# Two chained recurrences solved by sweeps: gates made further ahead, slopes from earlier squares, a late round in halves, another opening and another end

### Which function is being tuned?

```python
# first layer, over 512 steps of 256 values
xw = x @ Wx + b0
h = tanh(xw_t + h @ Wh)          # h starts as cond
z = x + hs
# second layer, over the same steps
gate = sigmoid(h @ Wh1.T + z_t @ Wz1.T + b1)
h = tanh(h * (1 - alpha) + gate * z_t)
out = z + hs
```

### What does the change do?

The weights of the recurrence come in a transfer of their own ahead of x's second part, and the warming burst has 6 matmuls in place of 8. LAG is 6 in place of 5; the gates are opened two steps ahead of the step that uses them, and their product with z is taken behind the mix of the step before. The slopes take the squares of the states one step earlier (the first one that of round 1's last state), and each is multiplied in behind the next step's mix. The gate banks are wiped and seeded one by one. In round 4, steps 2 to 7 mix and tanh in halves of 128 rows, in the two banks of the first layer's sums. The final comparison is made of differences: ScalarE sums rectified differences and squares per partition, and TensorE adds eight columns of one value. The repair loop is written as loops rather than unrolled.

```diff
-BURST = 8
+BURST = 6
 DMA_INC = 16
 TILE = 64
 L0_STEPS = SWEEPS * STEPS
-LAG = 5
+LAG = 6
...
+EXCESS_PARTS = [0, 1], [2, 3], list(range(4, 4 + PIECES))
+EXCESS = 4 + PIECES
+X_AHEAD = [(t + 3) % STEPS for t in range(-LEAD, -1)] + [(1 - LEAD) % STEPS, (2 - LEAD) % STEPS]
...
-            sp.dma_start(second_sb[:, :], second).then_inc(second_loaded, DMA_INC)
+            sp.dma_start(wh_flat[:, :], wh).then_inc(wh_loaded, DMA_INC)
             sp.dma_start(third_sb[:, :], third).then_inc(third_loaded, DMA_INC)
+            sp.dma_start(fourth_sb[:, :], fourth).then_inc(fourth_loaded, DMA_INC)
...
-            pe.wait_ge(second_loaded, DMA_INC)
-            multiply_x_ahead(0)
+            pe.wait_ge(wh_loaded, DMA_INC)
             for t in range(1 - LEAD, L0_STEPS):
                 recur0(t)
-                i = t + LEAD
+                if t == 1 - LEAD:
+                    pe.wait_ge(third_loaded, DMA_INC)
+                    multiply_x(sum0(t + 1), (t + 1) % STEPS)
+                i = t + LEAD - 1
                 if i < len(X_AHEAD):
-                    if i == 2:
-                        pe.wait_ge(third_loaded, DMA_INC)
+                    if i == 1:
+                        pe.wait_ge(fourth_loaded, DMA_INC)
                     multiply_x_ahead(i)
                 if t == 1:
-                    pe.wait_ge(xw_ready, len(X_AHEAD) + 2)
-                    for p in range(PIECES):
-                        wiped_bank = fill(gates_bank[p][:, 0:PIECE * NC * CHUNKS])
-                    wiped_bank.then_inc(wiped, 1)
-                since = t - (LAG - 3)
+                    wipe(0, 6)
+                if t == 2:
+                    wipe(1, 7)
+                if t == 3:
+                    wipe(2, 8)
+                    wipe(3, 8)
+                since = t - (LAG - 4)
...
                 if t == 27:
                     final_z(0, [1])
                 if t == 28:
-                    final_h(0)
+                    final_h(0, [0])
                 if t == 29:
+                    final_h(0, [1])
                     final_z(1, [0])
                 if t == 30:
                     final_z(1, [1])
-                if t == 31:
-                    final_h(1)
+            final_h(1)
...
-                if n == ROUNDS:
-                    pe.wait_ge(checked, 1)
-                    for i in range(2):
-                        count_flags(agree0[:, i].rearrange("p c r -> p (c r)"), start=i == 0)
-            pe.wait_ge(checked, 2)
-            for i in range(2):
-                count_flags(agree1[:, i].rearrange("p c r -> p (c r)"))
-            for p in range(PIECES):
-                pe.wait_ge(checked, 3 + p)
-                for i in range(2):
-                    done = count_flags(flat(agree_gates[:, i], p))
+            for columns, part in enumerate(EXCESS_PARTS):
+                pe.wait_ge(weighed, columns + 1)
+                for column in part:
+                    done = add_excess(column, start=column == 0, stop=column == EXCESS - 1)
             done.then_inc(counted, 1)
...
+            def late_step1(k):
+                for c in range(NC):
+                    act.wait_ge(mixed_ready, NC + h1_done(4, k, c))
+                    nc.scalar.activation(state1(4, k)[:, c, :], acc0[c][:, 0:CHUNKS], ACT.Tanh).then_inc(h1_ready, 1)
+            def square_last():
+                nc.scalar.activation(squares[:, 0], state1(SLOPED - 1, STEPS - 1), ACT.Square).then_inc(squared, 1)
             def square(k):
                 act.wait_ge(h1_ready, h1_done(SLOPED, k))
-                nc.scalar.activation(squares[:, k % 2], state1(SLOPED, k), ACT.Square).then_inc(squared, 1)
+                nc.scalar.activation(squares[:, (k + 1) % 2], state1(SLOPED, k), ACT.Square).then_inc(squared, 1)
...
+            def weigh_stretches(layer):
+                act.wait_ge(apart_made, 1 if layer == 0 else 3)
+                for i, sign in enumerate((1.0, -1.0)):
+                    weighed_i = nc.scalar.activation(unused[:, 2 * layer + i, :, 1:CHUNKS], (apart1 if layer else apart)[:, :, 1:CHUNKS], ACT.Relu,
+                                                     bias=limits[:, 0:1], scale=sign, accum_out=excess[:, 2 * layer + i:2 * layer + i + 1])
+                weighed_i.then_inc(weighed, 1)
+            def weigh_gates(p):
+                act.wait_ge(apart_made, (2, 4, 5, 6)[p])
+                nc.scalar.activation(unused_gates[:, p, :], apart_gates[:, p, :], ACT.Square, accum_out=square_sums[:, p:p + 1]).then_inc(summed_squares, 1)
...
                 since = t - LAG
                 if 0 <= since < 3 * STEPS:
                     n, k = since // STEPS + 1, since % STEPS
+                    step1(n, k)
                     if n == SLOPED and k > 0:
                         square(k - 1)
-                    step1(n, k)
-                    if n == SLOPED and k == STEPS - 1:
-                        square(k)
-                    if k % PIECE == 1:
-                        seed1(n, k // PIECE)
-                since = t - (LAG - 1)
-                if 0 <= since < 3 * STEPS and since % PIECE == 0:
+                    if n == SLOPED and k == 0:
+                        square_last()
+                since = t - (LAG - 2)
+                if 0 <= since < 3 * STEPS:
                     n, p = since // STEPS + 1, since % STEPS // PIECE
-                    if n == 1:
-                        keep(p)
-                    gate_in_place(n, p)
-                if t == 27:
+                    if since % PIECE == 0:
+                        if n == 1:
+                            keep(p)
+                        gate_in_place(n, p)
+                    else:
+                        seed1(n, p)
+                if t == 28:
                     keep(0, last=True)
-                if t == 28:
+                if t == 29:
                     gate_in_place(4, 0)
-                if t == 29:
+                if t == 30:
                     step1(4, 0)
-                if t == 30:
+                    keep(1, last=True)
+                if t == 31:
                     step1(4, 1)
-                    keep(1, last=True)
             gate_in_place(4, 1)
-            step1(4, 2)
+            late_step1(2)
...
+            weigh_gates(0)
             open_gate(ROUNDS + 1, 3, after=True)
-            act.wait_ge(act_told, 1)
-            act.sem_inc(act_told, -1)
+            weigh_stretches(1)
+            for p in range(1, PIECES):
+                weigh_gates(p)
+            act.wait_ge(summed_squares, PIECES)
+            nc.scalar.activation(excess[:, 4:EXCESS], square_sums[:, :], ACT.Relu, bias=limits[:, 1:2]).then_inc(weighed, 1)
...
+            def mix_late(k):
+                for c in range(NC):
+                    dve.wait_ge(h1_ready, h1_done(4, k - 1, c))
+                    if c == 0:
+                        dve.wait_ge(gated_ready, job(4, k // PIECE))
+                    nc.vector.scalar_tensor_tensor(acc0[c][:, 0:CHUNKS], before1(4, k)[:, c, :], leak[:, c:c + 1], ring(4, k // PIECE)[:, k % PIECE, c, :],
+                                                   ALU.mult, ALU.add).then_inc(mixed_ready, 1)
...
+            def gates_apart(p):
+                dve.wait_ge(gate_ready, job(ROUNDS + 1, p))
+                nc.vector.tensor_tensor(apart_gates[:, p, :], flat(gate, p), flat(gate_after, p), ALU.subtract).then_inc(apart_made, 1)
...
+                if since == -1:
+                    gate_z(1, 0)
                 if since == 0:
                     dve.wait_ge(begun, 2)
                     dve.sem_inc(starts_ready, NC)
                 if since >= 0:
                     n, k = since // STEPS + 1, since % STEPS
-                    if k % PIECE == 0:
-                        gate_z(n, k // PIECE)
                     mix(n, k)
-                    if n == SLOPED:
+                    behind = since + 1
+                    if behind % PIECE == 0 and behind < 3 * STEPS:
+                        gate_z(behind // STEPS + 1, behind % STEPS // PIECE)
+                    if n == SLOPED and k > 0:
+                        add_slope(k - 1)
+                    if n == SLOPED and k == STEPS - 1:
                         add_slope(k)
-                        if k == STEPS - 1:
-                            dve.wait_ge(newton, STEPS)
-                            slope_starts(n)
+                        dve.wait_ge(newton, STEPS)
+                        slope_starts(n)
                     elif n > SLOPED and k == 2:
                         slope_starts(n)
                     if k == STEPS - 1:
                         next_starts(n)
+                        if n == 3:
+                            gate_z(4, 0)
             n = 4
+            mix(n, 1)
             for k in range(2, STEPS):
                 if k % PIECE == 0:
                     gate_z(n, k // PIECE)
-                mix(n, k)
+                if k == 2:
+                    dve.wait_ge(h0_known, h0_done(L0_STEPS - 1))
+                mix_late(k)
```

(129 more changed lines are left out.)

31 lines of the change are left out of this document (15 added, 16 removed).

### Where does the old version spend its time?

The page is one execution under the profiler, slowest core; times in us unless marked ns, Lnnn a source line. Parts: engine busy times, 40 slices in busy tenths (PEclk is TensorE's granted clock), DMA queues, the critical chain, the costliest instruction groups (busy, mean ns, idle before and its releaser), DMA issues.

```text
span 112.9 us, 3675 instructions; the slowest of 8 cores (111.9 to 112.9 us)
## 1 busy us (share of the span) xinstructions
PE 80.2 (71%) x1412; PEld 62.7 (56%) x1412; DVE 70.1 (62%) x301; ACT 56.1 (50%) x228; POOL 15.7 (14%) x39
## 2 busy tenths in 40 slices
PE   5999999777653457753777784688766868778900
PEld 2499988556533446643665673686655646565300
DVE  0138754556564644548665745358999999999410
ACT  5031257655444244352554644346897979783000
POOL 2000244223331111111333240000000000000000
PEclk9999999999999975599999999999999999999985
DMA  3970000000000000000000000000000000022000
GB/s 80 251 227 7 6 0 6 3 0 6 0 3 0 6 0 0 6 0 0 0 6 0 6 6 0 0 6 0 3 0 6 0 3 0 6 91 95 0 12 0
DMA packets 1460, 2.36 MB, mean 21 GB/s; under 512 B 160, under 2 KB 800, under 8 KB 1440
## 3 DMA queue, kind: packets, MB, share of 16 engines
q1 hardware_dynamic: 1440, 2.10, 6.5%
HBM read 1.58 MB, written 0.52 MB: 19 GB/s over the span
## 4 chain that ended last, share of the span: by engine, by line
DVE 42%; ACT 23%; PE 20%; issue 9%; POOL 0%; ACTq 0%; DVEq 0%; POOLq 0%
DVE mixed L591 12%; DVE mixed L610 9%; ACT h L421 7%; PE gates_bank L243 6%; DVE mixed L581 6%; PE acc L243 6%; ACT gates_bank L437 4%; ACT gates_bank L453 4%; DVE gated L600 4%; PE acc L295 3%; PE acc L298 3%; DVE slopes L616 3%; DVE moves L634 2%; ACT pre L445 2%; ACT h L426 2%
## 5 line engine op out<-in xcount | busy, mean ns | idle before, releaser
L243 PE MATMUL gates_bank<-h,w1h_sb 128*64 128x128 f32 x512 | 36.5, 282 | 10.3 <-ACT h L426 4.9
L243 PEld LDWEIGHTS gates_bank<-h,w1h_sb 128*64 128x64 f32 x512 | 28.3, 140 | 15.1 <-ACT h L426 10.0
L243 PE MATMUL acc<-h,second_sb 128*64 128x64 f32 x528 | 23.8, 235 | 12.6 <-DVE acc L570 8.3
L243 PEld LDWEIGHTS acc<-h,second_sb 128*64 128x64 f32 x528 | 19.5, 145 | 18.7 <-issue 10.1
L421 ACT ACTIVATE h<-mixed 128x128 f32<-128x128 f32 x32 | 8.9, 278 | 28.4 <-DVE mixed L591 28.4
L591 DVE SCALAR_TENSOR_TENSOR mixed<-h,leak,mixed 128x64 f32<-128x64 f32 x64 | 15.4, 285 | 4.5 <-ACT h L421 2.7
L610 DVE SCALAR_TENSOR_TENSOR mixed<-h,leak,gated 128x64 f32<-128x64 f32 x64 | 15.3, 285 | 0.3 <-ACT h L426 0.2
L426 ACT ACTIVATE h<-mixed 128x64 f32<-128x64 f32 x64 | 13.1, 224 | 3.7 <-DVE mixed L610 3.1
L581 DVE TENSOR_TENSOR mixed<-gates_bank,z 128x256 f32<-128x256 f32 x16 | 6.9, 429 | 11.2 <-ACT gates_bank L437 11.1
L570 DVE COPY acc<-xw 128x128 f32<-128x128 f32 x36 | 10.4, 289 | 2.8 <-ACT h L411 2.3
L411 ACT ACTIVATE h<-acc 128x128 f32<-128x128 f32 x31 | 8.5, 275 | 5.0 <-PE acc L243 4.8
(11 more groups left out here) (64 smaller groups left out, 65.1 us busy)
## 6 DMA issues: line engine op xcount, KB each, us to landing
first_sb<-first_dram SPq DMA_DIRECT2D x1, 388.0 KB, 3.1
second_sb<-second_dram SPq DMA_DIRECT2D x1, 384.0 KB, 5.1
out_dram<-out_cols SPq DMA_DIRECT2D x3, 128.0 KB, 2.0
third_sb<-third_dram SPq DMA_DIRECT2D x1, 256.0 KB, 5.8
w1z_sb<-w1z_dram SPq DMA_DIRECT2D x1, 256.0 KB, 6.2
w1h_sb<-w1h_dram SPq DMA_DIRECT2D x1, 256.0 KB, 6.3
out_dram<-out_cols SPq DMA_DIRECT2D x2, 64.0 KB, 1.6
```

The source lines that it names most:

```text
L243: done = nc.tensor.matmul(out_rows[TILE * i:TILE * (i + 1)], w[:, c, o * P + TILE * i:o * P + TILE * (i + 1)], rows, start=start, stop=Fal ...
```

### How fast was the old version?

| | |
|---|---|
| median of 3 runs | 114.76 us (114.75 to 115.27) |
| the profiled execution | 114.73 us |
| its span (slowest core) | 112.9 us |
| PE busy | 80.2 us, 71% |
| DVE busy | 70.1 us, 62% |
| ACT busy | 56.1 us, 50% |
| chain that ended last | DVE 42%, ACT 23%, PE 20%, issue 9% |
| first_sb, second_sb from issue to landing | 388.0 KB in 3.1 us, 384.0 KB in 5.1 us |

### What happened to the run time?

Change in run time: -15.0%.

The kernel after takes 97.66 us (median of 4 runs, 97.12 to 98.13) against 114.88 us for the kernel before beside it (4 runs, 114.75 to 115.27): a ratio of 0.8495, 95% interval 0.8444 to 0.8546. The profiled execution's span fell from 112.9 to 95.9 us.

What follows compares the result with a forecast made beforehand. The prediction took a chain between in-order engines as the bound; -9.4 (rounds 1 to 3) + 0.5 (start) - 1.5 (round 4) - 1.8 (end) = -12.2 against 114.76, about 102.3, put at 101.5 for the clock; range 97 to 105.5 us.

Steps and rivals of the forecast that it cites:

- What bounds the stretch: Between 18 and 62 us no engine is full; a chain between in-order engines bounds, with 0.77 us square waits in round 2.
- The sizes of rounds 1 to 3: Rounds 1 to 3: 13.4 to about 10.6, 19.6 to 14 and 11.0 to 10 us, -9.4 us together.
- three windows of 44.0 us: Stretches at 18 to 31, 31 to 51 and 51 to 62 us, 13.40, 19.60 and 11.00 us long, used as base.
- Why a square taken from the state before: Round 2: the slope's square is taken from one step earlier and put behind the mix; no separate size given.
- Lag: At the start: the extra step of lag costs +1.2 us, partly given back by the earlier weights.
- The opening: At the start: earlier weights give back about 0.7 us, as the awaited DMA brings 256 in place of 384 KB.
- The wait of 1.25 us: In the opening: the first recurrence was said to wait 1.25 us for a DMA.
- Round 4: Round 4: halves shorten mix and tanh by 0.1 us on gated steps, 0.25 on others; first gates come earlier: -1.5 us.
- The end: Final comparison: counting matmuls (3.61 us) and the 0.41 us reduction go, ScalarE work and six one-column matmuls come: about -1.8 us.
- An undipped clock: Round 2: an undipped TensorE clock could give another microsecond, beyond the sum.

### Why was the prediction right, and where it was too small?

Lengths of rounds are counted from the first tanh of a round to that of the next, as medians of the cores in one profiled execution.

The main cause of the gain is that two waits left the chains of rounds 1 to 3, which became 15.25 us shorter, and each is shown by a run of its own. In round 2 of the kernel before, VectorE waited in each step for a square that ScalarE made only behind the next first-layer tanh, multiplied the slopes by it, and then seeded that layer's sums and mixed: a ring through three engines, 20.68 us for eight steps. With nothing changed in that kernel but the slope's product moved behind the next step's mix, it took 107.85 us against 115.33 and round 2 took 13.22 us. With the slopes put back into the kernel after, it took 107.21 us in place of 97.66 and round 2 19.70. The second wait is that for the gates in every second step. With gates one step ahead put back into the kernel after, it took 107.94 us in place of 97.66, and round 1 took 12.71 us, as in the kernel before, in place of 8.84.

The two gains don't simply add up. Round 2 became 9.56 us shorter: the slope's place gave 7.46 by itself, with the squares of one step earlier it was 0.41 longer again (13.22 to 13.63 us), and the gates gave 2.51 on top of the new slopes (13.63 to 11.12). Under the old slopes the same gates gave only 0.98 (20.68 to 19.70).

The prediction named both waits, forecast 101.5 us and gave a range from 97 to 105.5; 97.66 lies only 0.66 us inside its edge. The mechanism held, the sizes were too small, and the width of the range rather than the sum covered the result. The sum has a slip besides: 114.76 - 12.2 is 102.6 and not 102.3.

Point by point:

- What bounds the stretch. I said that no engine was full and that a chain of in-order engines ruled, with the waits for squares and for gates in it. That held, as above. I took a wait of 0.77 us for every step of round 2; the waits went from 0.75 to 1.43, 8.2 us for the eight in the kernel before, and the list of after has none. The Trainium skill, "Perfetto Trace Analysis", section "Identifying the Most-Contended Engine", says to optimize the engine with the highest occupancy first, and for TensorE to go by FLOP utilization and the busy share of its weight loads and not by that of its matmuls; by those shares VectorE with 62% stands ahead of TensorE with 56%. The trace agrees in part: the waits that were removed stood on VectorE, but its work hardly fell (70.1 to 65.7 us busy). What the same page says in "Optimization Strategy", to find the semaphore that a gap waits for and let that dependency start sooner, is what the change did; the trace agrees, by the waits for squares just given.
- The sizes of rounds 1 to 3 were the terms that were wrong: I put their gain at 9.4 us in sum and it was 15.25. Some 4.4 us of the gap are in the lengths after and 1.4 in those before, as I measured against three windows of 44.0 us where the three rounds take 45.4. For round 1 I had a floor of 1.16 us a step, a recurrence of 0.60 and half a gate product of 0.56, and 0.14 for losses: 10.6 us. In the chain of waits the half product holds TensorE only 0.44 us, which makes 1.06 a step with the recurrence's 0.62, and the loss didn't come: seven steps took 7.44 us, and the round 8.84. For round 2 I had 1.4 us a step as VectorE's work, 0.2 for losses and 1.2 for the new starts: 14 us. Seven steps took 8.34 us, 1.19 each, and the last, with the new starts, 2.76: 11.1 in all. VectorE's rows overlap, as a mix that began at 33.88 us behind a COPY of 0.29 that had begun at 33.67, so that lengths of rows summed up are too long there as well. For round 3 I had 10 us and it took 10.22; here only the base was short, 11.00 in place of 12.04 us.
- Why a square taken from the state before. I took it and the new place as one step. In the kernel before, the place alone was enough; with the earlier squares added it took 108.58 us, no less.
- Lag. I took 1.2 us for the extra step. From the end of the lead (t = -1) to round 1's first tanh it became 0.78 us longer (7.61 to 8.39). The kernel with the lag but with gates one step ahead shows that the lag shortens no round by itself: its rounds took 12.71, 13.63 and 13.14 us.
- The opening. I expected 0.7 us from a smaller transfer. The median core gained 0.43 us up to t = -1; the slowest lost 1.2 (12.49 to 13.72), because its first product began at 5.11 us in place of 4.52, when its transfer had landed, and its first five groups of products ran at 1.07 to 1.12 us in place of 0.64 to 0.69 (8.61 us from the first product to t = -1 in place of 7.97). I hadn't asked what a shorter burst does when data come late. The wait of 1.25 us that I gave to the first recurrence was that of a product of x ahead of it. Over all traced kernels, ten of 32 cores had four to six such slow groups behind 6 warming matmuls, and none of 32 more than two behind 8.
- Round 4. I said -1.5; on the slowest core it was 13.11 to 11.73, -1.38. With its last six steps whole again it took 12.27, so the halves hold 0.54 and the rest came from elsewhere; that the first gates' earlier place gave it is argued, not shown.
- The end. I said -1.8; from round 8's first tanh to the check's last operation it was 10.86 before and 9.48 after, and from there to the end of the span 5.1 and 4.1: -2.4 in all. The second part I hadn't counted. The repair loop's code became shorter and one hand-over of semaphores went; which of these gave the microsecond stays open.

An undipped clock was to give up to a microsecond in round 2. The granted clock did go from 0.80 over round 2 before to 1.00 in after's. It was more effect than cause: with the slope's place alone moved it was 0.98 over round 2, and in the kernel before it fell behind a stretch in which TensorE stood waiting for more than half of the time (busy 2.22 of 4.93 us). There, two steps of the round at a clock of 1.00 took 4.93 us (32.80 to 37.73), the next two, at 0.90, 4.96, and two at 0.50 took 5.18, so the dip was worth some 0.3 us over these six steps. Where TensorE is the bottleneck it is worth more: with the slopes put back into the kernel after, the first four steps of round 3 took 5.20 to 5.48 us on the six cores with a clock of 0.62 to 0.67, and 3.83 on the two with 1.00.

### What carries over to other kernels?

When several in-order engines share a loop, look in each iteration for the operation that waits for something made in another engine's next iteration, and put it behind the work that the others wait for; one operation moved gave 7.5 us here, of 17 in all. Make what a step uses far enough ahead that no engine's queue has it next to its use, but check that the lead and not the lag brings the gain, and expect that one such wait hides the other. Take a floor from how long work holds its engine in the chain, not from the lengths of single rows, as rows of one engine overlap: half a gate product has a row of 0.64 us and held TensorE 0.44. And look at a low clock only where TensorE is the bottleneck: two steps at half the clock cost 0.25 us in round 2 of the kernel before, while four at 0.64 cost 1.5 us in a round that TensorE bounds.

### What did the runs show of the hardware?

The first groups of sixteen matmuls took 1.12 us on some cores and 0.69 on others, in one execution. In the kernel before, with 8 warming matmuls, the first group was at 1.12 on three cores of eight; in the kernel after, with 6, on seven, and on its two latest cores the groups stayed slow until those that began at 8.68 and 8.27 us; with 8 in the kernel after it was 1.12 on five, and no group that began behind 6.68 us was slow. In round 2 of the kernel before, where the granted clock was 0.50 (42.69 to 47.87 us), a group of the first layer's recurrence took 1.12 us too, and 0.69 where it was 1.00 (32.80 to 37.73 us):

```profile
34.40 0.69 PE L243 MATMUL acc<-h,second_sb 128*64 128x64 f32 x16 [1.37 <-DVE acc L570]
...
44.42 1.12 PE L243 MATMUL acc<-h,second_sb 128*64 128x64 f32 x16 [0.61 <-DVE acc L570]
```

So the slow groups of the opening are as long as those at half the clock. The Trainium skill, "TensorE: Matmul & The Clock Gate", section "What's actually happening", has the engine throttled by default and released by activity. The granted clock that the profile shows for 5 to 10 us of the kernel after, core 1, is 1.00 all the same:

```profile
5.00:10.00 5.00, 4.89 (x94) 4.87 (x96) 0.57 (x5) 1.24 (x5) 0.00 (x0) 1.00 0.63 163
```

So that it is the clock in the opening is likely by the lengths, and not shown by the recorded clock.

A sum that ScalarE takes along with an activation is an instruction of its own behind it. The timeline of after, core 1, in the final check:

```profile
90.42 0.40 ACT L502 ACTIVATE unused_gates<-apart_gates 128x256 f32<-128x256 f32 x1
90.72 0.19 ACT L502 ACTIVATION_READ_ACCUMULATOR unused_gates<-apart_gates 128x1 f32 x1
90.94 0.30 ACT L601 ACTIVATE excess<-square_sums,limits 128x4 f32<-128x4 f32 x1
```

Each pair takes about 0.40 us from start to start, and five such pairs stand in a row at the end, with the last activation behind them. The two pairs for the first layer stand between round 8's tanhs, at 85.62 to 86.49 us, and the next tanh began at 86.39; VectorE's mix waited 0.37 us for it:

```profile
86.63 0.49 DVE L678 SCALAR_TENSOR_TENSOR mixed<-h,leak,gated 128x64 f32<-128x64 f32 x2 [0.37 <-ACT h L451]
```
